# A fused Mamba and mixture-of-experts kernel: z's silu by exponential and logarithm, other engines for centring and scaling, a second load queue

## What was changed

The per-partition tensor is split: its first 155 columns (A, gates, convolution, D) are loaded from ScalarE's DMA queue, the rest from the SP queue. TensorE projects chunks 0 to 2 before chunk 3. VectorE loses z_bias and the centring of x and of the gate's weights; ScalarE copies the means out of PSUM, and GpSimd centres from that copy. GpSimd also normalises z in place, ahead of its outer products. The silu of z becomes z * exp(-ln(1 + exp(-z))): three ScalarE passes over all four chunks after the scans 5, 8 and 10, with no table load, and a product on GpSimd behind `inject 2`, in place of four Silu passes between two table loads after scan 11. The token means are made from the copy by two small matmuls, and the transposes and copies of du for chunks 2 and 3 come earlier in the orders of TensorE and ScalarE. `SUMS_FIRST = True` leaves the order as it was.

```diff
-Z_AFTER = 5
+Z_AFTER_HALF = {5: "exp_z", 8: "log_z", 10: "sigmoid_z"}
+DU_ON_PE = {2: 3, 3: 5}
+DU_ON_ACT = {2: 4, 3: 7}
+SUMS_FIRST = True
...
+            if (c, step) == (0, "suffix"):
+                yield "mean", 0
...
                 yield "log", 3
-            if k == 5:
+            if k == DU_ON_ACT[2]:
-            if k == 8:
+            if k == DU_ON_ACT[3]:
-            if k % UNITS == UNITS - 1 and k < len(LEADS) - 1:
+            if k % UNITS == UNITS - 1 and k < len(LEADS) - 1 and SUMS_FIRST:
+            if k % UNITS == UNITS - 1 and k < len(LEADS) - 1 and not SUMS_FIRST:
+                yield "sums", k // UNITS
...
-        if what == "scan" and k == HALVES * Z_AFTER + 1:
-            yield "gate", 0
+        if what == "scan" and k in Z_AFTER_HALF:
+            yield Z_AFTER_HALF[k], 0
...
     yield from weighs(3, 4)
+    yield "dt_first", 2
-    yield "dt_first", 2
+    yield "gate", 0
...
     for m in range(2, pairs):
+        if m == DU_ON_PE[3]:
+            yield "du", 3
         yield "arg", 2 * m
-        if m == 4:
+        if m == DU_ON_PE[2]:
             yield "du", 2
-        if m == 5:
-            yield "du", 3
...
-WARM_AT_START, WARM_BEFORE_ARGS = 3, 0
+WARM_AT_START = 3
+N_FIRST = sum(n for _, n in PER_PARTITION[:7])
+PROJECT_ORDER = ((0, 0), (1, 0), (2, 0), (0, 1), (1, 1), (2, 1), (3, 0), (3, 1))
...
-            sp.dma_start(per_p[:], per_partition).then_inc(per_p_loaded, DMA)
+            sp.dma_start(per_p[:, N_FIRST:], per_partition[:, N_FIRST:]).then_inc(rest_loaded, DMA)
...
-            sp.wait_ge(z_ready, NW)
+            sp.wait_ge(z_ready, 1)
...
                 nc.gpsimd.tensor_tensor(z_rstd[:], z_rstd[:], minus_half.broadcast_to([P, NW]), ALU.pow).then_inc(z_scale, 1)
+                for c in range(NW):
+                    pool.wait_ge(z_scale, 2)
+                    nc.gpsimd.tensor_scalar(z[:, c, 0:HALF], z[:, c, 0:HALF], z_mv[:, c, 0:1], z_rstd[:, c:c + 1], ALU.subtract, ALU.mult
+                                            ).then_inc(z_scale, 1)
+            def centre_x():
+                pool.wait_ge(x_loaded, DMA)
+                pool.wait_ge(means_ready, 1)
+                nc.gpsimd.tensor_tensor(x2[:], x2[:], means[:, None, 0:HALF].broadcast_to([P, NW, HALF]), ALU.subtract).then_inc(x_centred, 1)
+                nc.gpsimd.tensor_tensor(token_w[:, :, 0:NX], gate_w[:, :, 0:NX], means[:, None, HALF:HALF + NX].broadcast_to([P, NW, NX]),
+                                        ALU.subtract).then_inc(x_centred, 1)
+            def gate_z():
+                pool.wait_ge(z_act, 3)
+                nc.gpsimd.tensor_tensor(z_gate[:], z_gate[:], z[:, :, 0:HALF], ALU.mult).then_inc(z_ready, 1)
...
+            centre_x()
...
-            act.wait_ge(per_p_loaded, DMA)
+            act.dma_start(per_p[:, 0:N_FIRST], per_partition[:, 0:N_FIRST]).then_inc(first_loaded, DMA)
+            act.wait_ge(first_loaded, DMA)
...
+            act.wait_ge(stat_done, 1)
+            nc.scalar.activation(means[:], ps[:, STAT_BANK, 0:HALF + NX], ACT.Copy).then_inc(means_ready, 1)
...
-            def gate_z():
-                act.wait_ge(z_step, NW + 2)
-                nc.scalar.preload_act_table_set("silu_and_others")
-                for c in range(NW):
-                    nc.scalar.activation(z_gate[:, c, :], z[:, c, 0:HALF], ACT.Silu, scale=z_rstd[:, c:c + 1],
-                                         bias=z_bias[:, c:c + 1]).then_inc(z_ready, 1)
-                nc.scalar.preload_act_table_set("natural_log_exp_and_others")
+            def exp_z():
+                act.wait_ge(z_scale, Z_SCALED)
+                nc.scalar.activation(z_gate[:], z[:, :, 0:HALF], ACT.Exp, scale=-1.0).then_inc(z_act, 1)
+            def log_z():
+                act.wait_ge(z_act, 1)
+                nc.scalar.activation(z_gate[:], z_gate[:], ACT.Ln, bias=one).then_inc(z_act, 1)
+            def sigmoid_z():
+                act.wait_ge(z_act, 2)
+                nc.scalar.activation(z_gate[:], z_gate[:], ACT.Exp, scale=-1.0).then_inc(z_act, 1)
...
-                act.wait_ge(x_centred, CENTRED)
+                act.wait_ge(mean_kept, 1)
...
-            dve.wait_ge(z_step, NW + 1)
-            dve.wait_ge(z_scale, 2)
-            nc.vector.scalar_tensor_tensor(z_bias[:], z_mv[:, :, 0], -1.0, z_rstd[:], ALU.mult, ALU.mult).then_inc(z_step, 1)
-            dve.wait_ge(stat_done, 1)
-            nc.vector.tensor_tensor(x2[:], x2[:], ps[:, STAT_BANK, None, 0:HALF].broadcast_to([P, NW, HALF]), ALU.subtract).then_inc(x_centred, 1)
-            nc.vector.tensor_copy(kept_mean[:], ps[:, STAT_BANK, HALF:HALF + TT]).then_inc(x_centred, 1)
-            nc.vector.tensor_tensor(token_w[:, :, 0:NX], gate_w[:, :, 0:NX],
-                                    ps[:, STAT_BANK, None, HALF + TT:HALF + TT + NX].broadcast_to([P, NW, NX]), ALU.subtract).then_inc(x_centred, 1)
...
+            def keep_mean():
+                dve.wait_ge(stat_done, 2)
+                nc.vector.tensor_copy(kept_mean[:], ps[:, MEAN_BANK, 0:TT]).then_inc(mean_kept, 1)
...
-                dve.wait_ge(z_ready, c + 1)
+                dve.wait_ge(z_ready, 1)
...
-            for k in range(KC):
-                for c in range(NW):
-                    last = project_in(c, k)
-                    if k == KC - 1:
-                        last.then_inc(in_done, 1)
+            for c, k in PROJECT_ORDER:
+                last = project_in(c, k)
+                if k == KC - 1:
+                    last.then_inc(in_done, 1)
             pe.wait_ge(pool_consts, POOL_CONSTS)
             pe.wait_ge(x_loaded, DMA)
             for c in range(NW):
                 nc.tensor.matmul(ps[:, STAT_BANK, 0:HALF], one_of_dm.broadcast_to([P, P]), x2[:, c, :], start=c == 0, stop=False)
-            for t in range(TT):
-                for c in range(NW):
-                    nc.tensor.matmul(ps[:, STAT_BANK, HALF + t:HALF + t + 1], x2[:, c, t * P:(t + 1) * P], one_of_dm, start=False, stop=False)
-
-            pe.wait_ge(per_p_loaded, DMA)
+            pe.wait_ge(rest_loaded, DMA)
             for c in range(NW):
-                last = nc.tensor.matmul(ps[:, STAT_BANK, HALF + TT:HALF + TT + NX], one_of_dm.broadcast_to([P, P]), gate_w[:, c, 0:NX],
+                last = nc.tensor.matmul(ps[:, STAT_BANK, HALF:HALF + NX], one_of_dm.broadcast_to([P, P]), gate_w[:, c, 0:NX],
...
-            keep_warm(WARM_BEFORE_ARGS)
+            pe.wait_ge(means_ready, 1)
+            for t in range(TT):
+                last = nc.tensor.matmul(ps[:, MEAN_BANK, t:t + 1], means[:, t * P:(t + 1) * P], ident[:, 0:1], start=True, stop=True)
+            last.then_inc(stat_done, 1)
...
                     pe.wait_ge(bt_ready, TT)
+                elif bank == MEAN_BANK:
+                    pe.wait_ge(mean_kept, 1)
-                    pe.wait_ge(x_centred, CENTRED)
+                    pe.wait_ge(means_ready, 1)
```

More of the change, by code:

```diff
@@ L262 @@
 Y_BANK = 4
-STAT_BANK = 6
+STAT_BANK, MEAN_BANK = 6, 7
 DOWN_BANKS = (5, 5, 6, 6, 7, 7, 0, 0, 3)
@@ L390, in mamba_moe_kernel @@
         z_rstd = sb("z_rstd", [P, NW])
-        z_bias = sb("z_bias", [P, NW])
         z_gate = sb("z_gate", [P, NW, HALF])
@@ L397, in mamba_moe_kernel @@
         kept_mean = sb("kept_mean", [P, TT])
+        means = sb("means", [P, HALF + NX])
         tokens = sb("tokens", [P, TT, NX + 1])
@@ L421, in mamba_moe_kernel @@
         in_loaded = [sem(f"in_loaded{k}") for k in range(KC)]
-        per_p_loaded = sem("per_p_loaded")
+        first_loaded = sem("first_loaded")
+        rest_loaded = sem("rest_loaded")
         dt_loaded = sem("dt_loaded")
@@ L482, in mamba_moe_kernel @@
         z_step = sem("z_step")
+        z_act = sem("z_act")
         bt_ready = sem("bt_ready")
@@ L496, in mamba_moe_kernel @@
         x_centred = sem("x_centred")
+        means_ready = sem("means_ready")
+        mean_kept = sem("mean_kept")
         norm_step = sem("norm_step")
@@ L514, in mamba_moe_kernel @@
         POOL_CONSTS = 12 + NX
-        CENTRED, ROUTE_GAP, ROUTE_STEPS = 3, 11, 20
+        CENTRED, Z_SCALED, ROUTE_GAP, ROUTE_STEPS = 2, 2 + NW, 11, 20
         NORM_VAR, NORM_MEAN, NORM_STEPS = 2, 3, 4
@@ L669, in _ @@
                     inject(k)
+                if what == "gate":
+                    gate_z()
                 if what == "weigh":
@@ L811, in _ @@
                     exp_unit(k)
-                if what == "gate":
-                    gate_z()
+                if what == "exp_z":
+                    exp_z()
+                if what == "log_z":
+                    log_z()
+                if what == "sigmoid_z":
+                    sigmoid_z()
                 if what == "sums":
@@ L966, in _ @@
                     make_du(k)
+                if what == "mean":
+                    keep_mean()
                 if what == "keep":
```

## The program it belongs to

```python
# x (4, 512, 512), ctx (4, 512, 256); 512 channels, 16 states each
def ssm(ctx, z):
    u = silu(causal_conv4(in_proj(ctx)) + conv_b)
    dt, B, C = split(x_proj(u))                 # 16 rows each
    delta = softplus(dt_proj(dt) + dt_b)
    state = state * exp(delta * A) + (delta * u) * B     # over the tokens
    y = (state * C).sum(states) + D * u
    return y * silu(z)
x = x + tanh(g0) * ssm(ctx, layernorm(x))       # z is the normalised x
x = x + tanh(g1) * moe(layernorm(x))            # 8 experts, top 2, and a shared one
```

## The kernel as it stood

| what | value |
|---|---|
| time, median of 3 runs | 153.09 us (152.91 to 153.87) |
| profiled execution, its own time | 152.22 us |
| its span on the slowest core | 150.5 us (cores 147.6 to 150.5) |
| PE busy | 128.8 us (86%) |
| DVE busy | 111.6 us (74%) |
| POOL busy | 96.1 us (64%) |
| ACT busy | 86.0 us (57%) |
| GpSimd product 128x1024, L637 | 2364 ns each, 12 times |
| GpSimd product 128x256, L679 | 729 ns each, 9 times |
| last wait of GpSimd for an injected state | 1.92 us, up to 101.89 us |

### Profiler output for the unedited kernel

How to read it: one execution, slowest core, us unless ns; L and a number is a source line. 1 busy time by engine, 2 the same in 40 slices (tenths; PEclk the granted TensorE clock), 3 DMA queues, 4 the chain that set the end, 5 groups by cost and what they waited for, 6 DMA issues and landing times.

```text
span 150.5 us, 2269 instructions; the slowest of 8 cores (147.6 to 150.5 us)
## 1 busy us (share of the span) xinstructions
PE 128.8 (86%) x750; PEld 68.5 (46%) x750; DVE 111.6 (74%) x189; ACT 86.0 (57%) x179; POOL 96.1 (64%) x81
## 2 busy tenths in 40 slices
PE   6899985499968998795544999998999999999991
PEld 4347522144425433432114343566676688644440
DVE  5029962989943699999944979979895149998981
ACT  3068469279491399797798319768996016461000
POOL 5249999129992998299991899959992023570000
PEclk9999999879995599999996599998799999999999
DMA  5999404088984015489603008800000000000101
GB/s 131 223 235 323 179 9 139 0 161 252 281 301 92 2 20 96 102 247 334 257 0 63 7 0 270 335 29 0 4 2 0 0 0 4 0 0 0 70 0 70
DMA packets 5631, 15.94 MB, mean 106 GB/s; under 512 B 570, under 2 KB 1242, under 8 KB 4980
## 3 DMA queue, kind: packets, MB, share of 16 engines
q1 hardware_dynamic: 5620, 15.80, 36.2%
HBM read 11.05 MB, written 0.56 MB: 77 GB/s over the span
## 4 chain that ended last, share of the span: by engine, by line
PE 58%; ACT 13%; POOL 10%; DVE 7%; issue 4%; DMA 4%; SPq 1%; DVEq 0%; POOLq 0%
PE ps L1154 15%; PE ps L1292 11%; PE ps L1347 10%; POOL diag_a L615 10%; PE ps L1211 6%; PE ps L1170 5%; DMA per_p<-in_per_partition 4%; PE ps L1185 4%; ACT ps L777 4%; ACT lead_sum L748 3%; ACT ps L756 3%; PE ps L1205 2%; DVE lead L917 2%; DVE states L937 1%; ACT z_gate L734 1%
## 5 line engine op out<-in xcount | busy, mean ns | idle before, releaser
L1154 PE MATMUL ps<-diag_a,suffix 128*128 128x512 f32 x64 | 37.8, 700 | 4.8 <-DVE suffix L891 3.6
L637 POOL TENSOR_TENSOR states<-dd_own,b_own 128x1024 f32<-128x1024 f32 x12 | 28.1, 2364 | 6.1 <-issue 6.1
L756 ACT ACTIVATE ps<-ps 128x512 f32<-128x512 f32 x32 | 18.8, 589 | 20.6 <-PE ps L1154 20.5
L777 ACT ACTIVATE ps<-dd_own,per_p 128x255 f32<-128x255 f32 x64 | 27.9, 470 | 1.7 <-DVE states L937 0.8
L937 DVE TENSOR_TENSOR_SCAN states<-ps,states 128x512 f32<-128x512 f32 x20 | 24.2, 1212 | 2.2 <-ACT ps L777 2.2
L917 DVE TENSOR_TENSOR lead<-ps,du_t 128x512 f32<-128x512 f32 x32 | 21.6, 676 | 3.9 <-ACT ps L756 3.8
L661 POOL TENSOR_TENSOR states<-states,c_own 128x1024 f32<-128x1024 f32 x10 | 23.6, 2364 | 0.0
L1292 PE MATMUL ps<-x,w_down 128*128 128x256 f32 x72 | 19.8, 418 | 0.3 <-issue 0.3
L1154 PEld LDWEIGHTS ps<-diag_a,suffix 128*128 128x128 f32 x64 | 11.7, 214 | 15.8 <-issue 11.3
L615 POOL TENSOR_TENSOR diag_a<-ident,per_p 128x2048 f32<-128x2048 f32 x4 | 14.3, 3610 | 4.5 <-ACT per_p L687 4.5
L1347 PE MATMUL ps<-w_up,diag_a 128*128 128x512 f32 x36 | 15.9, 592 | 0.0
(11 more groups left out here) (139 smaller groups left out, 180.0 us busy)
## 6 DMA issues: line engine op xcount, KB each, us to landing
dd_own<-dd SPq DMA_DIRECT2D x16, 256.0 KB, 4.5
w_down<-in_down_w SPq DMA_DIRECT2D x2, 1152.0 KB, 10.2
states<-in_down_rows SPq DMA_DIRECT2D x1, 2048.0 KB, 9.4
w_up<-in_up_w SPq DMA_DIRECT2D x1, 1280.0 KB
z<-in_xz SPq DMA_DIRECT2D x1, 1024.0 KB, 11.3
w_up<-in_up_w SPq DMA_DIRECT2D x1, 1024.0 KB
states<-in_in_wT SPq DMA_DIRECT2D x2, 256.0 KB, 4.0
states<-in_ctxT SPq DMA_DIRECT2D x2, 256.0 KB, 4.7
```

What stands on the lines that cost most here:

```text
L637: nc.gpsimd.tensor_tensor(block_states(j).rearrange("p (s l) -> p s l", l=HALF), dd_own[:, j % DD_RING, 1, None, :].broadcast_to([P, OWN, ...
L756: nc.scalar.activation(bank, bank, ACT.Exp).then_inc(lead_exp, 1)
L777: nc.scalar.activation(decay_bank(h)[:, k * HALF + 1:(k + 1) * HALF], dd_own[:, j % DD_RING, 0, 1:HALF], ACT.Exp, scale=a_own[:, j, s:s + ...
L1154: nc.tensor.matmul(ps[:, bank, :], suffix[:, c, t * P:(t + 1) * P], diag_a[:, c, g * GROUP:(g + 1) * GROUP, :].rearrange("p n e -> p (n e) ...
```

## Timing with the edit

Faster: a run takes 4.7% less time than it did.

The kernel after takes 146.02 us (median of 4 runs, 144.79 to 146.56) against 153.0 us for the kernel before: ratio 0.9527, 95% interval 0.9484 to 0.957, some 7 us less. Medians here are over all runs of a kernel, ratios over the runs in the chip's usual, faster state alone, so that one need not follow exactly from the other. The profiled execution took 145.98 us, its span on the slowest core (core 3) is 144.2 us.

The account below looks back on a forecast made before the run. The prediction took a start-up chain (small tensors' load, diag_a, z_rstd, VectorE's centring) to bound the kernel up to 28.4 us. Its terms, -3.8 - 2.0 + 0.5 - 0.5 = -5.8 us, gave 147.3 us, range 144.8 to 150.3.

Parts of the forecast that it names:

- two large terms: The predicted gains at the start-up, minus 3.8 us, and from replacing z's silu on ScalarE, minus 2 us.
- The start: Start-up until the first suffix: VectorE's waits go, ScalarE then limits, and the suffix starts near 23.9 us instead of 27.66: -3.8.
- The early load: Start-up: the small part of per_p on its own queue lets diag_a start about 4 us sooner.
- GpSimd's added work at the start: GpSimd at start-up: z scaling (4 of about 0.73) and centring (2.4) end near 29 us and should cost nothing.
- The silu block: ScalarE's 4.6 us z silu block becomes three passes, 3.45 us together: minus 1.2 of work and most of the stall, -2.0.
- GpSimd's product behind the third injection: GpSimd's new product (2.4 us) behind inject 2, where GpSimd waits only 1.9 us: costs 0.5 us.
- The du copies: Sooner du copies let the first pick start about 0.5 us sooner: -0.5.
- The strongest case against: GpSimd's two-operand scaling takes 2.4 us a chunk, outer products start 7 us late, injects slip: about 155 us.

## Looking back

### Why the time came out as predicted, and which steps did not

The prediction was 147.3 us (144.8 to 150.3), measured were 146.02 against 153.0 before. (Beside the runs told below the kernel before took 152.2 us, beside the one with a single load queue 152.7, so they are given as ratios to it too; the whole change has 0.9527.) The total held partly by luck: its two large terms were each wrong by more than 2 us, in opposite directions. The main cause of the gain is the middle of the kernel, from the start of states of chunk 1 to that of chunk 2: it took between 19.7 and 20.8 us, by core, and takes 15.9 us on all now, because VectorE no longer stands idle 2.04 + 2.33 us in it. That is 4.5 of the 7.9 us by which the spans of the cores fell in the mean.

- The start, -3.8 us predicted: this step failed. The reasoning was that VectorE's wait for z_rstd and the late load of the small tensors held the first product, that both go, and that ScalarE then limits, with the convolution about 1 us sooner. The waits do go, but TensorE's input projection limits, not ScalarE: the first product moved from 28.91 to 27.27 us in the mean of the cores, and from 28.40 us on the slowest core before (core 1) to 29.15 on the slowest after (core 3). The rows it rested on were those of one core, whose projection was the quickest of the eight (it ended at 11.9 us, on the others at 12.3 to 14.8), so that the wait looked dearest there: the first product came 16.5 us behind the projection's end on it, 14.0 to 16.4 us on the others. After the change it comes 13.0 us behind on all cores, which is worth 2.5 us in the mean; but the projection itself ended 0.84 us later in the mean, at 12.7 to 16.2 us by core. What differs between the cores is how many of TensorE's first passes come every 0.85 us instead of every 0.43: the quicker pace begins between 6.5 and 12.1 us. On the four cores with the latest end TensorE was idle 1.6 to 1.95 us before the inputs landed, on the others 0.4 to 0.7. With three more dummy matmuls (matmuls whose results nobody reads) at its start every projection ended by 13.7 us, and the kernel took 144.07 us, 0.9428 of the kernel before. Whether the idle time makes the slow passes isn't shown: other runs have a core that was idle 1.81 us and fast at once, and one that was idle 0.11 us and slow.
- The early load, credited with part of that: it did not advance the first product. With the tensor in one piece on the old queue the first product came at 26.27 us in the mean, 13.0 to 13.5 us behind the projection's end. The projection also began earlier there, at 4.59 us in the mean and in the kernel before at 4.87, where four profiled kernels with two queues and three dummy matmuls have 5.17 to 5.34; that points to the second transfer slowing the inputs, though no run was made for it. What the early load does buy is that GpSimd has room for its added scaling and centring: without it the next stage was 2.3 us longer, as ScalarE waited for first decays that GpSimd had behind its outer products, and the kernel took 147.17 us (0.9619 of the kernel before). The Trainium skill, in "DMA: Bandwidth & Descriptors", section "Issuing engines are not separate DMA queues", says that transfers of several issuing engines share the same 16 DMA engines and interleave; the later start of the projection would agree with it.
- GpSimd's added work at the start, taken as 4 x 0.73 + 2.4 us, done near 29 us and free: a scaling pass takes 1.22 us, not 0.73, and the centring ends at 31.7 us on the quickest core and at 35.2 us on the slowest. The first injection began 0.8 us after its state was written, on both of these cores, and VectorE waited 0.5 us for it on every core.
- The silu block, -2.0 us predicted: mis-sized, the stage shrank by 4.5. The step counted ScalarE's saved work and part of the stall. It overlooked one line of the change: GpSimd now scales the first decays of chunk 2 before two outer products instead of after them. With the silu block alone put back the stage took 19.7 us and the kernel 149.27 (0.978 of the kernel before); with that line alone put back, 19.9 us and 149.08 (0.9777); with both, 19.9 us and 148.78 (0.9752). Either one holds ScalarE at the same place, so the gain needs both edits; had the line not been there, the predicted -2.0 would have been near zero.
- GpSimd's product behind the third injection, +0.5 us predicted: the next stage grew by 0.46 us in the mean, so the size came out, but the product alone doesn't make it. With the silu block put back and the product gone that stage took 18.62 us; with the product kept and only the line for the first decays put back it took 18.52, and with both put back 18.49. In these runs GpSimd waited 3.1 to 3.5 us at the third injection, on all cores, where with the whole change it doesn't wait there at all. That fits a product that costs only once this slack is gone; the short stage without the product was not run.
- The du copies, -0.5 us predicted: the stage with them shrank by 0.7 us on four cores (17.67 to 16.97) and by up to 2.1 us on the others. They were not put back alone, so how much of it is theirs stays open; so does the worth of the new order of the projection.
- The strongest case against, scaling passes of 2.4 us each and 155 us in all: the passes took 1.22, half of that.

The last gate came 0.87 us sooner behind the start of states of chunk 3, in the mean, for which the prediction had no term. That stage took 17.2 us on a core whose granted clock stayed at 1.00 in the kernel after, and 19.75 us on a core of the kernel before whose granted clock was 0.50 from 100 to 104 us. What sets this wasn't tried.

### What to carry to other kernels

A stall has every cause that would still hold the engine if the first were gone: before pricing an edit, look for the second wait that ends just before the one in view. Here the block ended at 77.7 us and the hidden input had come at 77.2, and each alone cost all of it (19.7 and 19.9 us for the stage, 15.9 with neither). Read a start-up on all cores, not on the slowest alone: its rows are those of one draw, and the wait that stands out on it can be partly hidden on the others.

### What the runs showed of the hardware

- TensorE's first passes of the projection came every 0.85 us, twice the later 0.43, on all 8 cores of the kernel after, up to 12.1 us on core 3, while the granted clock read 1.00 in that stretch. The window's columns are TensorE's busy time and instructions, the granted clock, and DMA's share and GB/s; kernel after, core 3:

```profile
8.00:12.00 4.00, 4.00 (x6) 1.00 0.94 261
```

  So at the start of this trace the pace is read from the distance of the weight loads, not from the granted clock. The Trainium skill, in "TensorE: Matmul & The Clock Gate", section "Part 1: The HAM clock gate (the "warmup" mystery)", gives 1.2 GHz to an engine that has been idle and 2.4 GHz to a busy one; the factor of two in the rows agrees.
- A Silu of 128x256 took 587 ns with a scale and a bias from per-partition columns (kernel before) and 400 ns without them (silu block put back alone). The Trainium skill, in "ScalarE: Activation LUTs", section "What ACT_TABLE_LOAD costs", puts about 93 ns on each such operand; the 187 ns for two agree. Over the four passes this is 0.75 us of the block, and the likely rest of the stage before (20.37 us against 19.91 with the silu block and the late scaling of the first decays put back, whose Silu passes have no such operands); that was not tried by itself.
- On GpSimd a subtract and multiply of 128x256 with two per-partition columns took 1.22 us, a plain product of two 128x256 tensors 0.73 us (0.72 in the kernel after).
